# A DLRM tower on one NeuronCore: Gram forms mixed within each two fills, the first broadcast ids loaded by two queues, and a second one-hot chunk of ScalarE in the second pass

## The chip, the cores and the metric

The kernel runs on one core of a Trainium2 chip. The metric is device time in microseconds, the median of three runs; lower is better. The engines are named by their work: TensorE (PE in the rows, its weight loads PEld), VectorE (DVE), ScalarE (ACT), GpSimd (POOL) and SyncE (SP), which here only issues DMA transfers.

## What is computed

512 samples have a dense vector of 128 values and 26 ids, each into a table of its own with rows of 128 values (11 of 1000 rows, 6 of 1250, 8 of 12500 and one of 125000). Per sample, the 27 vectors give 351 pair products, and these with the dense vector (twice) go through three layers.

```python
e = jnp.stack([tbl_0[ids[:, 0]], ..., tbl_25[ids[:, 25]]], axis=1)
combined = jnp.concatenate([dense[:, None, :], e], axis=1)
interactions = jnp.einsum('bfd,bgd->bfg', combined, combined)
iu, ju = jnp.triu_indices(27, k=1)
z = jnp.concatenate([dense, interactions[:, iu, ju]], axis=1)
h = jnp.concatenate([z, dense], axis=1)
h = jnp.maximum(h @ W_top1 + b_top1, 0.0)
h = jnp.maximum(h @ W_top2 + b_top2, 0.0)
y = h @ W_top3
```

## The kernel before

The batch is four tiles of 128 samples. `feat` holds all 27 features as 128 values on the partitions, one column per sample and feature.

**Picking.** Twelve small tables are read by matmul. A table of 1000 rows is 8 chunks of 128 rows (the one of 1250 is 10). For each chunk a one-hot matrix says for each sample whether its id is this row; TensorE multiplies the chunk with it, once for the high part of the table (`table_hi`, made by ScalarE) and once for the remainder (`table_lo`, made by VectorE), and adds up in `picked_ps`. A *pass* does one group of tables: the first three passes have one table each, the others mostly two. The ids of a group come from HBM broadcast to all 128 partitions (`wanted`, three buffers). VectorE makes the one-hots of all chunks of a pass but the last, in a ring of six buffers, with one instruction each (L610). ScalarE makes the last one in two instructions: `measure` writes the distance of the id from the row number (L756), `mark` turns it into a one-hot (L766); its ring has two buffers. Between the one-hots VectorE makes the low parts (L615), half a table each (`make_pass_of_one`, `make_pass_of_two`). `pick_next` (L384) waits for a chunk's one-hot and, at the first and the middle chunk, for the low part.

**The start.** SP issues in order: `ids` (28 KB, for GpSimd's gathers), the two halves of the first table, the second table, the second group's ids, and so on. ScalarE issues the first broadcast ids, 256 KB, on its own queue (L806). TensorE runs ten warm-up matmuls (L522), and `pick_first` takes four high parts, then their four low parts, then the same for the other half.

**Gathering.** The other 14 features are gathered by GpSimd row by row, 56 indirect transfers (L355), in the order of tiles; TensorE transposes them four features at a time (L423) and VectorE or ScalarE copies them into `feat`.

**Gram fills.** A *fill* is the Gram matrix of 32 samples in one PSUM bank; a tile has four (`FILLS`), numbered k, and the banks alternate. There are two forms. *By sample* (L441): 32 matmuls of 27 x 27, each at one of four column positions, 32 apart. *Pair form* (L449): 16 matmuls of 64 x 54, each for two samples side by side, at one of two column positions; half of what it writes isn't used. Each matmul here leaves two records in the trace, and so does its weight load. Before, tiles 0 and 1 are by sample, tiles 2 and 3 in pair form (`TILES_BY_SAMPLE`). Behind each fill VectorE and ScalarE copy two quarters each from PSUM into `gram` (L662, L788), and a fill waits for the copies of the one two before it. When a tile's four fills are copied, DMA transfers (L286) move its blocks to the partitions where layer 1 wants them (`pairs`).

The order of TensorE's work is written out by hand (L520 to L597): all passes with the transposes in between, tiles 0 and 1 fill by fill (two at a time) between the chunks of the last two passes, then layers of one tile under the fills and transposes of the next; the four fills of tile 3 stand in a row.

## Time and profile before

| | us |
|---|---|
| median of 3 runs | 106.24 |
| lowest, highest | 106.12, 106.41 |
| profiled execution, its own time | 107.04 |
| its span | 105.2 |
| TensorE busy in the span | 99.2 (94%) |
| VectorE busy | 74.2 (70%) |
| ScalarE busy | 54.5 (52%) |
| GpSimd busy | 63.5 (60%) |
| granted TensorE clock | full in all 40 slices |

Busy times overlap each other. The span is the time from the first to the last instruction; the profiled execution's own time has 1.84 us around it. The number behind L is a line of the kernel above; lines of the changed kernel differ.

### The profile page before, as it was taken

The numbers are of one execution on the slowest core, as the hardware profiler recorded it, in microseconds if no ns is written. First come the engines' busy times: TensorE is split into PE (matmuls) and PEld (weight loads), VectorE is DVE, ScalarE is ACT, GpSimd is POOL, SyncE is SP. The second block draws the span as 40 slices with busy tenths as digits, with TensorE's granted clock in tenths as the row PEclk, the third lists the DMA queues.
The fourth block names the chain that finished last, engine by engine and source line by source line (L and its number), as shares of the span: only waits on it lengthen the run. The fifth ranks groups of instructions, "written<-read, shape, count | busy, mean of one in ns | idle before, by whom it ended". The sixth has DMA issues, their size and how long they took to land.

```text
span 105.2 us, 3166 instructions
## 1 busy us (share of the span) xinstructions
PE 99.2 (94%) x1304; PEld 86.9 (83%) x1304; DVE 74.2 (70%) x155; ACT 54.5 (52%) x96; POOL 63.5 (60%) x67
## 2 busy tenths in 40 slices
PE   3999999699999999999999979899999999999992
PEld 3976767588888789989987869799999999998980
DVE  4499999999799999999996427463647443752111
ACT  5287889992599945982756224412413202550140
POOL 3377787778877777887788777777777100006000
PEclk9999999999999999999999999999999999999999
DMA  2999999999941699921121233233322310002000
GB/s 53 221 364 402 396 388 392 386 383 343 335 145 50 145 353 413 345 63 45 45 56 45 61 92 88 57 73 83 74 57 61 83 34 6 0 6 54 21 0 1
DMA packets 7952, 16.36 MB, mean 155 GB/s; under 512 B 1933, under 2 KB 3969, under 8 KB 7938
## 3 DMA queue, kind: packets, MB, share of 16 engines
q1 hardware_dynamic: 5750, 12.15, 32.3%
q0 software_dynamic: 1888, 3.69, 13.0%
q10 hardware_dynamic: 300, 0.32, 1.6%
q8 instruction: 10, 0.16, 0.7%
q14 instruction: 4, 0.03, 0.1%
HBM read 15.37 MB, written 0.00 MB: 146 GB/s over the span
## 4 chain that ended last, share of the span: by engine, by line
PE 92%; DVE 3%; issue 2%; POOL 1%; ACT 0%; POOLq 0%; DVEq 0%
PE picked_ps L373 44%; PE picked_ps L488 9%; PE gram_ps L449 8%; PE gram_ps L441 7%; PE picked_ps L505 7%; PE transposed_ps L423 6%; PE gram_ps L522 4%; PE transposed_ps L517 2%; PE picked_ps L462 2%; PE gram_ps L488 1%; PE picked_ps L474 1%; DVE table_lo L615 1%; DVE onehot_dve L610 1%; PE gram_ps L474 0%; DVE distance L675 0%
## 5 line engine op out<-in xcount | busy, mean ns | idle before, releaser
L355 POOL DMA_INDIRECT rows<-tbl,ids_sb x56 | 60.8, 1086 | 19.6 <-issue 16.8
L373 PE MATMUL picked_ps<-onehot_dve,table_hi 128*128 128x512 f32 (+1 forms) x114 | 37.0, 350 | 1.1 <-DVE table_lo L615 0.9
L373 PE MATMUL picked_ps<-onehot_dve,table_lo 128*128 128x512 f32 (+1 forms) x114 | 35.6, 339 | 0.0
L610 DVE TENSOR_SCALAR onehot_dve<-wanted_sb,row_small 128x512 fp32r<-128x512 int32 (+1 forms) x63 | 31.6, 545 | 1.4 <-DMA wanted_sb<-pick_ids 1.3
L373 PEld LDWEIGHTS picked_ps<-onehot_dve,table_hi 128*128 128x128 f32 x114 | 21.5, 190 | 5.5 <-issue 1.7
L373 PEld LDWEIGHTS picked_ps<-onehot_dve,table_lo 128*128 128x128 f32 x114 | 21.4, 188 | 2.4 <-DVE table_lo L615 0.2
L662 DVE COPY tables_sb<-gram_ps 27x216 f32<-27x216 f32 x32 | 12.3, 383 | 9.6 <-PE gram_ps L441 6.4
L788 ACT COPY tables_sb<-gram_ps 27x216 f32<-27x216 f32 x32 | 10.7, 333 | 13.4 <-PE gram_ps L441 7.4
L615 DVE TENSOR_TENSOR table_lo<-tables_sb,table_hi 128x512 fp32r<-128x512 f32 (+1 forms) x24 | 16.5, 688 | 0.0
L739 ACT CAST table_hi<-tables_sb 128x1024 fp32r<-128x1024 f32 (+1 forms) x11 | 11.4, 1069 | 6.9 <-PE picked_ps L373 6.8
L777 ACT COPY feat<-picked_ps 128x512 f32<-128x512 f32 (+1 forms) x9 | 9.2, 1017 | 4.6 <-PE picked_ps L373 4.6
L488 PE MATMUL picked_ps<-wanted_sb,w_pairs_sb 128*128 128x128 f32 x84 | 10.7, 275 | 0.0
L488 PEld LDWEIGHTS picked_ps<-wanted_sb,w_pairs_sb 128*128 128x128 f32 x84 | 10.0, 192 | 0.0
L286 POOL DMA_DIRECT2D wanted_sb<-tables_sb x3 | 1.8, 610 | 12.9 <-DVE tables_sb L662 12.9
L441 PE MATMUL gram_ps<-feat 128*27 128x27 f32 x512 | 8.2, 193 | 1.2 <-issue 0.5
L441 PEld LDWEIGHTS gram_ps<-feat 128*27 128x27 f32 x512 | 6.5, 104 | 3.0 <-issue 2.1
L649 DVE COPY feat<-transposed_ps 128x512 f32<-128x512 f32 (+1 forms) x9 | 5.7, 630 | 4.6 <-PE transposed_ps L423 4.5
L795 ACT ACTIVATE tables_sb<-picked_ps,columns_sb 128x128 f32<-128x128 f32 x7 | 2.2, 365 | 12.2 <-PE picked_ps L488 12.2
L756 ACT ACTIVATE distance<-wanted_sb,row_small_negated 128x512 f32<-128x512 int32 (+1 forms) x9 | 7.4, 818 | 2.1 <-DMA wanted_sb<-pick_ids 2.1
L423 PE MATMUL transposed_ps<-identity,rows 128*128 128x128 f32 x56 | 8.4, 276 | 0.0
L449 PE MATMUL gram_ps<-feat 128*64 128x54 f32 x256 | 8.3, 223 | 0.0
L449 PEld LDWEIGHTS gram_ps<-feat 128*64 128x64 f32 x256 | 7.8, 138 | 0.5
(46 smaller groups left out, 93.0 us busy)
## 6 DMA issues: line engine op xcount, KB each, us to landing
tables_sb<-pick_tables SPq DMA_DIRECT2D x10, 512.0 KB, 5.8
wanted_sb<-pick_ids SPq DMA_DIRECT2D x4, 512.0 KB, 5.8
rows<-tbl,ids_sb POOLq DMA_INDIRECT x56, 5.0
wanted_sb<-pick_ids SPq DMA_DIRECT2D x3, 256.0 KB, 5.9
w_pairs_sb<-w_pairs SPq DMA_DIRECT2D x1, 768.0 KB, 8.3
tables_sb<-pick_tables SPq DMA_DIRECT2D x1, 640.0 KB, 8.0
tables_sb<-pick_tables SPq DMA_DIRECT2D x2, 256.0 KB, 4.4
w_dense_sb<-w_dense SPq DMA_DIRECT2D x1, 512.0 KB, 6.5
```

The costliest lines, as they stand in the source:

```text
L355: pool.indirect_dma_start(rows[t % (TILES - 1)][:, f, :], None, tables[f], bass.IndirectOffsetOnAxis(ap=ids_sb[:, t * NG + f:t * NG + f + ...
L373: last = nc.tensor.matmul(picked_ps[p % 2][:, a, 0:width], part[g % 2][:, a * n + c, :], onehot[:, a, 0:width], start=c == 0 and part is t ...
L423: last = nc.tensor.transpose(transposed_ps[m % T_BANKS][:, n, :], rows[t % (TILES - 1)][:, f, :], identity[:])
L441: last = nc.tensor.matmul(gram_ps[k % 2][QUAD * j:QUAD * j + NF, r * NF:(r + 1) * NF], sample, sample, start=True, stop=True, tile_positio ...
L449: last = nc.tensor.matmul(gram_ps[k % 2][2 * QUAD * half:2 * QUAD * (half + 1), r * 2 * NF:(r + 1) * 2 * NF], both.rearrange("p b f -> p ( ...
L488: last = nc.tensor.matmul(h1_products(m, n), w_pairs_sb[:, c, n * P:(n + 1) * P], pairs[:, c, samples_of(m)], start=False, stop=c == KC - ...
L610: dve.tensor_scalar(onehot_dve[m % DVE_RING][:, 0:n, 0:width], wanted[i][:, 0:n, samples], row_numbers(g)[:, c:c + 1], None, ALU.is_equal) ...
L615: dve.tensor_tensor(table_lo[g % 2][:, part, :], table[k % RAW][:, first:end, :], table_hi[g % 2][:, part, :].bitcast(F32), ALU.subtract). ...
L662: last = dve.tensor_copy(*gram_copy(t, k, j))
L739: nc.scalar.copy(table_hi[g % 2][:, part, :], table[k % RAW][:, 0:chunks(g), :]).then_inc(hi_made, 1)
L777: nc.scalar.copy(feat[:, samples, first:first + n], picked_ps[p % 2][:, 0:n, 0:width].rearrange("d a s -> d s a")).then_inc(picked_copied, 1)
L788: last = nc.scalar.copy(*gram_copy(t, k, j))
```

## The change

1. `by_sample(t, k)` replaces the tile number: fills 0 and 2 of each tile are by sample, 1 and 3 in pair form, except that fill 1 of tile 0 is by sample too. The copies take the form of their fill.
2. The first broadcast ids are split by partitions: ScalarE's queue loads partitions 0 to 63, SP's the others, ahead of everything else it issues. VectorE and ScalarE wait for both. VectorE makes five one-hots ahead of its first low part instead of four.
3. In the second pass ScalarE makes two one-hot chunks, so VectorE makes six instead of seven. The counters of ScalarE's one-hots now run by chunk, and a new semaphore says that the one which isn't the last of its pass has been used.

```diff
--- before.py
+++ after.py
@@ -31,6 +30,7 @@
 WANTED = 3
 DVE_RING = 6
 ACT_RING = 2
+PASSES_WITH_TWO_OF_ACT = (1,)
 
 COLUMN_BLOCKS = ((0, 4), (4, 4), (8, 4), (12, 4), (16, 4), (20, 2), (22, 2), (24, 2))
 CHUNK_BLOCKS = ((1, 4), (2, 3), (0, 5, 6, 7))
...
@@ -82,8 +82,20 @@
     def table_rows(k):
         return sum(MEDIUM_ROWS if n in MEDIUM else SMALL_ROWS for n in range(k)), P * chunks_of_table(k)
 
+    def act_chunks(p):
+        return 2 if p in PASSES_WITH_TWO_OF_ACT else 1
+
     def dve_chunks(p):
-        return chunks(passes[p][0]) - 1
+        return chunks(passes[p][0]) - act_chunks(p)
+
+    def act_number(p, i):
+        return sum(act_chunks(h) for h in range(p)) + i
+
+    def act_pass(m):
+        return next(p for p in range(PASSES) if m < act_number(p + 1, 0))
+
+    def is_last_of_pass(m):
+        return act_number(act_pass(m) + 1, 0) == m + 1
 
     def dve_number(p, c):
         return sum(dve_chunks(h) for h in range(p)) + c
...
@@ -94,6 +106,9 @@
     assert pick_tables.shape[0] == sum(table_rows(NP - 1))
 
     LAST = TILES - 1
+
+    def by_sample(t, k):
+        return k % 2 == 0 or (t == 0 and k == 1)
 
     def samples_of(t):
         return slice(t * P, (t + 1) * P)
...
@@ -302,11 +319,12 @@
                 if g >= WANTED:
 
                     sp.wait_ge(onehot_made_dve, dve_number(g - WANTED + 1, 0))
-                    sp.wait_ge(onehot_made_act, g - WANTED + 1)
+                    sp.wait_ge(onehot_made_act, act_number(g - WANTED + 1, 0))
                 n = len(groups[g])
                 sp.dma_start(wanted[g % WANTED][:, 0:n, :], pick_ids[groups[g][0]:groups[g][0] + n, :].unsqueeze(0).to_broadcast(
                     [P, n, B])).then_inc(wanted_loaded[g % WANTED], 16)
 
+            sp.dma_start(wanted[0][P // 2:P, 0, :], pick_ids[0:1, :].to_broadcast([P // 2, B])).then_inc(first_ids_loaded, 16)
             sp.dma_start(ids_sb[:], ids).then_inc(ids_loaded, 16)
             first_rows = pick_tables[0:P * SMALL_CHUNKS, :].rearrange("(p c) d -> p c d", p=P)
             half = SMALL_CHUNKS // 2
...
@@ -391,8 +409,9 @@
                     pe.wait_ge(onehot_made_dve, m + 1)
                     pick_chunk(p, c, onehot_dve[m % DVE_RING]).then_inc(onehot_used_dve, 1)
                 else:
-                    pe.wait_ge(onehot_made_act, p + 1)
-                    pick_chunk(p, c, onehot_act[p % ACT_RING]).then_inc(picked, 1)
+                    m = act_number(p, c - dve_chunks(p))
+                    pe.wait_ge(onehot_made_act, m + 1)
+                    pick_chunk(p, c, onehot_act[m % ACT_RING]).then_inc(picked if is_last_of_pass(m) else onehot_used_act, 1)
 
             def pick(p):
                 pick_begin(p)
...
@@ -434,7 +453,7 @@
 
                     pe.wait_ge(gram_copied_act, FILLS * t + k - 1)
                     pe.wait_ge(gram_copied_dve, FILLS * t + k - 1)
-                if t < TILES_BY_SAMPLE:
+                if by_sample(t, k):
                     for r in range(RUN):
                         for j in range(QUADS):
                             sample = feat[:, t * P + RUN * (QUADS * k + j) + r, 0:NF]
...
@@ -677,10 +696,11 @@
             dve.memset(feat[:, :, NF:PITCH], 0.0).then_inc(gaps_cleared, 1)
             dve.wait_ge(row_numbers_made, 2)
             half = SMALL_CHUNKS // 2
-            make_onehots(0, 0, half)
+            dve.wait_ge(first_ids_loaded, 16)
+            make_onehots(0, 0, half + 1)
             dve.wait_ge(hi_made, 1)
             low_part(0, 0, 0, 0, half)
-            make_onehots(0, half, half + 2)
+            make_onehots(0, half + 1, half + 2)
             dve.wait_ge(hi_made, 2)
             low_part(0, 0, 0, half, SMALL_CHUNKS)
             make_onehots(0, half + 2)
...
@@ -745,30 +765,37 @@
                 for a in range(len(groups[g])):
                     high_part(g, a)
 
-            def measure(p):
+            def measure(p, b=0):
                 g, samples = passes[p]
-                i, c, n, width = g % WANTED, chunks(g) - 1, len(groups[g]), samples.stop - samples.start
+                i, c, n, width = g % WANTED, dve_chunks(p) + b, len(groups[g]), samples.stop - samples.start
+                m = act_number(p, b)
                 negated = row_small_negated if chunks(g) == SMALL_CHUNKS else row_medium_negated
                 act.wait_ge(wanted_loaded[i], 16 * (g // WANTED + 1))
-                if p > 0:
-
-                    act.wait_ge(onehot_made_act, p)
+                if m > 0:
+
+                    act.wait_ge(onehot_made_act, m)
                 nc.scalar.activation(distance[:, 0:n, 0:width], wanted[i][:, 0:n, samples], ACT.Abs,
                                      bias=negated[:, c:c + 1]).then_inc(distance_made, 1)
 
-            def mark(p):
+            def mark(p, b=0):
                 g, samples = passes[p]
                 n, width = len(groups[g]), samples.stop - samples.start
-                if p >= ACT_RING:
-
-                    act.wait_ge(picked, p - ACT_RING + 1)
-                act.wait_ge(distance_made, p + 1)
-                nc.scalar.activation(onehot_act[p % ACT_RING][:, 0:n, 0:width], distance[:, 0:n, 0:width], ACT.Relu, bias=1.0,
+                m = act_number(p, b)
+                if m >= ACT_RING:
+
+                    earlier = m - ACT_RING
+                    if is_last_of_pass(earlier):
+                        act.wait_ge(picked, act_pass(earlier) + 1)
+                    else:
+                        act.wait_ge(onehot_used_act, sum(not is_last_of_pass(x) for x in range(earlier + 1)))
+                act.wait_ge(distance_made, m + 1)
+                nc.scalar.activation(onehot_act[m % ACT_RING][:, 0:n, 0:width], distance[:, 0:n, 0:width], ACT.Relu, bias=1.0,
                                      scale=-1.0).then_inc(onehot_made_act, 1)
 
             def make_onehot(p):
-                measure(p)
-                mark(p)
+                for b in range(act_chunks(p)):
+                    measure(p, b)
+                    mark(p, b)
 
             def copy_picked(p):
                 g, samples = passes[p]
...
@@ -803,11 +830,12 @@
                 samples = slice(samples_of(first).start, samples_of(last).stop)
                 nc.scalar.copy(y_row[:, samples], transposed_ps[1 - last // LAST][:].rearrange("p n s -> p (n s)")[0:1, samples]).then_inc(y_copied, 1)
 
-            nc.scalar.dma_start(wanted[0][:, 0, :], pick_ids[0:1, :].to_broadcast([P, B])).then_inc(wanted_loaded[0], 16)
+            nc.scalar.dma_start(wanted[0][0:P // 2, 0, :], pick_ids[0:1, :].to_broadcast([P // 2, B])).then_inc(wanted_loaded[0], 16)
             act.wait_ge(row_numbers_made, 2)
             nc.scalar.activation(row_small_negated[:], row_small[:], ACT.Copy, scale=-1.0).then_inc(rows_negated, 1)
             nc.scalar.activation(row_medium_negated[:], row_medium[:], ACT.Copy, scale=-1.0).then_inc(rows_negated, 1)
             act.wait_ge(rows_negated, 2)
+            act.wait_ge(first_ids_loaded, 16)
             measure(0)
             half = SMALL_CHUNKS // 2
             act.wait_ge(first_half_loaded, 16)
```

VectorE at the start, from its first one-hots (L610, in the changed kernel L629) and low parts (L615, L634) on. Before:

```order
L610 TENSOR_SCALAR onehot_dve<-wanted_sb,row_small 128x512 x4
L615 TENSOR_TENSOR table_lo<-tables_sb,table_hi 128x512
L610 TENSOR_SCALAR onehot_dve<-wanted_sb,row_small 128x512 x2
L615 TENSOR_TENSOR table_lo<-tables_sb,table_hi 128x512
L610 TENSOR_SCALAR onehot_dve<-wanted_sb,row_small 128x512 x2
L615 TENSOR_TENSOR table_lo<-tables_sb,table_hi 128x512
L610 TENSOR_SCALAR onehot_dve<-wanted_sb,row_small 128x512 x2
L615 TENSOR_TENSOR table_lo<-tables_sb,table_hi 128x512
L610 TENSOR_SCALAR onehot_dve<-wanted_sb,row_small 128x512 x5
```

After:

```order
L629 TENSOR_SCALAR onehot_dve<-wanted_sb,row_small 128x512 x5
L634 TENSOR_TENSOR table_lo<-tables_sb,table_hi 128x512
L629 TENSOR_SCALAR onehot_dve<-wanted_sb,row_small 128x512
L634 TENSOR_TENSOR table_lo<-tables_sb,table_hi 128x512
L629 TENSOR_SCALAR onehot_dve<-wanted_sb,row_small 128x512 x2
L634 TENSOR_TENSOR table_lo<-tables_sb,table_hi 128x512
L629 TENSOR_SCALAR onehot_dve<-wanted_sb,row_small 128x512 x2
L634 TENSOR_TENSOR table_lo<-tables_sb,table_hi 128x512
L629 TENSOR_SCALAR onehot_dve<-wanted_sb,row_small 128x512 x4
```

One one-hot of the first pass has moved ahead of the first low part, and the run behind the second pass's low parts has four instead of five.

ScalarE from the second table's high part on (`table_hi`), with what each waits for. Before:

```order
L739 CAST table_hi<-tables_sb 128x1024 [waits table_loaded1]
L756 ACTIVATE distance<-wanted_sb,row_small_negated 128x512 [waits onehot_made_act,wanted_loaded1]
L766 ACTIVATE onehot_act<-distance 128x512 [waits distance_made]
L739 CAST table_hi<-tables_sb 128x1024 [waits table_loaded2,picked]
L777 COPY feat<-picked_ps 128x512 [waits picked]
L756 ACTIVATE distance<-wanted_sb,row_small_negated 128x512 [waits onehot_made_act,wanted_loaded2]
L766 ACTIVATE onehot_act<-distance 128x512 [waits distance_made,picked]
```

After:

```order
L759 CAST table_hi<-tables_sb 128x1024 [waits table_loaded1]
L777 ACTIVATE distance<-wanted_sb,row_small_negated 128x512 [waits onehot_made_act,wanted_loaded1]
L792 ACTIVATE onehot_act<-distance 128x512 [waits distance_made]
L777 ACTIVATE distance<-wanted_sb,row_small_negated 128x512 [waits onehot_made_act,wanted_loaded1]
L792 ACTIVATE onehot_act<-distance 128x512 [waits distance_made,picked]
L759 CAST table_hi<-tables_sb 128x1024 [waits table_loaded2,picked]
L804 COPY feat<-picked_ps 128x512 [waits picked]
L777 ACTIVATE distance<-wanted_sb,row_small_negated 128x512 [waits onehot_made_act,wanted_loaded2]
L792 ACTIVATE onehot_act<-distance 128x512 [waits distance_made,onehot_used_act]
```

A second distance and mark stand ahead of the third table's high part, and the mark waits for the first pass.

TensorE at the first two fills of tile 1. Before:

```order
L373 MATMUL picked_ps<-onehot_dve,table_lo 128x256
L441 MATMUL gram_ps<-feat 27x27 [waits dense_copied,gaps_cleared,picked_copied,gram_copied_act,picked_copied_dve,gram_copied_dve,evacuated_act,evacuated_dve]
L441 MATMUL gram_ps<-feat 27x27 x31
L441 MATMUL gram_ps<-feat 27x27 [waits gram_copied_dve,gram_copied_act]
L441 MATMUL gram_ps<-feat 27x27 x31
L423 MATMUL transposed_ps<-identity,rows 128x128 [waits gathered2_0,evacuated_act]
```

After:

```order
L391 MATMUL picked_ps<-onehot_dve,table_lo 128x256
L460 MATMUL gram_ps<-feat 27x27 [waits dense_copied,gaps_cleared,picked_copied,gram_copied_act,picked_copied_dve,gram_copied_dve,evacuated_act,evacuated_dve]
L460 MATMUL gram_ps<-feat 27x27 x31
L468 MATMUL gram_ps<-feat 64x54 [waits gram_copied_dve,gram_copied_act]
L468 MATMUL gram_ps<-feat 64x54 x15
L442 MATMUL transposed_ps<-identity,rows 128x128 [waits gathered2_0,evacuated_act]
```

The second of the two fills has gone from 32 matmuls of 27 x 27 to 16 of 64 x 54; what they wait for is the same.

## Rows read from the trace of the kernel before

**Rows 1.** Page, part 4: share of the chain that ended last, by engine
```profile
PE 92%; DVE 3%; issue 2%; POOL 1%; ACT 0%; POOLq 0%; DVEq 0%
```

**Rows 2.** Chain piece by piece, at the start: start us, us, what
```profile
8.57 0.49 DVE onehot_dve L610
...
19.78 7.71 PE picked_ps L373 x32
```

**Rows 3.** Timeline of VectorE, first passes: start us, us, then [idle before <-releaser]
```profile
4.89 1.76 DVE L610 TENSOR_SCALAR onehot_dve<-wanted_sb,row_small 128x512 fp32r<-128x512 int32 x4 [1.34 <-DMA wanted_sb<-pick_ids]
...
11.36 2.06 DVE L610 TENSOR_SCALAR onehot_dve<-wanted_sb,row_small 128x512 fp32r<-128x512 int32 x5
```

**Rows 4.** Timeline of ScalarE, second pass
```profile
8.58 0.72 ACT L756 ACTIVATE distance<-wanted_sb,row_small_negated 128x512 f32<-128x512 int32 x1
9.33 0.63 ACT L766 ACTIVATE onehot_act<-distance 128x512 fp32r<-128x512 f32 x1
10.80 1.05 ACT L739 CAST table_hi<-tables_sb 128x1024 fp32r<-128x1024 f32 x1 [0.83 <-PE picked_ps L373]
```

**Rows 5.** Timeline of TensorE, first matmul of the fourth pass
```profile
19.78 0.47 PE L373 MATMUL picked_ps<-onehot_dve,table_hi 128*128 128x512 f32 x1 [0.86 <-DVE table_lo L615]
```

**Rows 6.** DMA issues of the first 3 us: KB each, us to landing
```profile
wanted_sb<-pick_ids ACTq DMA_DIRECT2D x1, 256.0 KB, 4.0
ids_sb<-ids SPq DMA_DIRECT2D x1, 28.0 KB, 3.4
...
wanted_sb<-pick_ids SPq DMA_DIRECT2D x1, 256.0 KB, 5.9
```

**Rows 7.** Timeline of SP's issues
```profile
0.75 0.41 SPq L310 DMA_DIRECT2D ids_sb<-ids  x1
1.22 0.41 SPq L313 DMA_DIRECT2D tables_sb<-pick_tables  x1
...
2.62 0.43 SPq L307 DMA_DIRECT2D wanted_sb<-pick_ids  x1
```

**Rows 8.** Windows: us, busy by engine (x instructions), PEclk, DMA share, GB/s
```profile
4.80:19.78 14.98, 14.00 (x59) 10.32 (x59) 14.89 (x32) 13.08 (x17) 11.93 (x11) 1.00 1.02 386
...
51.98:53.71 1.73, 1.66 (x130) 1.41 (x129) 1.70 (x5) 0.80 (x3) 1.43 (x2) 1.00 0.14 38
55.79:57.66 1.87, 1.70 (x129) 1.44 (x128) 1.10 (x3) 1.69 (x3) 1.56 (x2) 1.00 0.11 26
59.74:62.73 2.99, 2.30 (x130) 1.83 (x129) 0.76 (x2) 0.66 (x2) 2.32 (x3) 1.00 0.33 83
65.20:67.73 2.53, 2.24 (x129) 1.84 (x128) 1.47 (x4) 1.30 (x3) 1.92 (x3) 1.00 0.27 64
73.39:75.39 2.00, 2.00 (x65) 1.94 (x64) 1.38 (x4) 0.95 (x4) 1.53 (x2) 1.00 0.37 92
...
89.10:93.23 4.13, 4.08 (x129) 3.92 (x128) 2.92 (x8) 2.32 (x8) 0.00 (x0) 1.00 0.00 0
```

**Rows 9.** Timeline of TensorE's weight loads, first two fills of tile 1
```profile
59.74 0.65 PEld L441 LDWEIGHTS gram_ps<-feat 128*27 128x27 f32 x54
60.63 0.42 PEld L441 LDWEIGHTS gram_ps<-feat 128*27 128x27 f32 x32 [0.24 <-issue]
61.52 0.16 PEld L441 LDWEIGHTS gram_ps<-feat 128*27 128x27 f32 x5 [0.47 <-issue]
```

**Rows 10.** Timeline of ScalarE, first Gram copies of tile 1
```profile
61.92 0.67 ACT L788 COPY tables_sb<-gram_ps 27x216 f32<-27x216 f32 x2 [3.16 <-PE gram_ps L441]
```

**Rows 11.** Last gather, its landing, and the last transposes
```profile
81.06 0.94 POOL L355 DMA_INDIRECT rows<-tbl,ids_sb  x1 [0.30 <-issue]
...
rows<-tbl,ids_sb POOLq DMA_INDIRECT x4, 2.6
...
87.90 0.38 PE L423 MATMUL transposed_ps<-identity,rows 128*128 128x128 f32 x2
```

**Rows 12.** Timeline of TensorE's weight loads, last tile's first pair products
```profile
97.07 0.52 PEld L488 LDWEIGHTS gram_ps<-wanted_sb,w_pairs_sb 128*128 128x128 f32 x4 [0.22 <-DMA wanted_sb<-tables_sb]
```

5 lines of the change are left out of this document (3 added, 2 removed).

## The prediction

> **What bounds the kernel now.** I first read the shares of busy time and the chain of waits on the page, then the chain piece by piece, then each place where the chain leaves TensorE. TensorE holds 92% of the chain, VectorE 3% and "issue" 2% [rows 1]. So a gain needs less TensorE time on the chain, or one of its few pauses to shrink. There are two kinds of pauses.
>
> The first is the start. The chain goes over VectorE at 8.57 and comes back to stay on TensorE at 19.78 [rows 2]. The row of TensorE at 19.78 shows what ended the pause: 0.86 us for `table_lo` of VectorE [rows 5]. In the stretch 4.80 to 19.78 VectorE is busy 14.89 of 14.98 us, TensorE 14.00 [rows 8]. So until 19.78 VectorE sets the pace: what its first one-hot waits for, and how much it has to do. Behind it the chain is TensorE's own work (7.71 us of matmuls and on), so time won before 19.78 is kept.
>
> The second is the Gram fills, in windows of two each [rows 8]. Two by-sample fills take 1.73 and 1.87 in tile 0, but 2.99 and 2.53 in tile 1, though they are the same 128 matmul records; two pair fills take 2.00, and the four of tile 3 take 4.13, or 1.03 each. The pauses inside tile 1 are put down to "issue", the longest 0.47 us before 61.52 [rows 9], and no other engine is named. So a by-sample fill costs 0.87 when it runs freely and a pair fill 1.00, but many by-sample fills close together stall.
>
> **Part 1, the second ScalarE chunk.** VectorE loses one one-hot of 512 ids in the second pass: 2.06 / 5 = 0.41 us [rows 3], in the stretch where it sets the pace. ScalarE gains a distance and a mark, started 0.75 apart, 1.35 us of work [rows 4]. The distance fits in its idle 0.83 us before 10.80. The mark needs the first pass picked, which is what ends that idle time, so it goes ahead of the next `make_high` and moves it by 0.63 minus what the first pass ends earlier: from 10.80 to about 11.1, done near 12.2. VectorE wants that table behind the five one-hots begun at 11.36, so near 13.4 now and 12.6 then, and 0.4 us of slack is left and I cost it at nothing. If that cover goes, each 0.1 us of ScalarE is 0.1 us of the chain. `load_wanted(4)` on SP now waits for two marks of ScalarE, the later near 11.7; VectorE's own last one-hot of that pass, which it waits for too, is no earlier. Gain: 0.41.
>
> **Part 2, the first ids by two queues.** Now 256 KB go on ScalarE's queue and land 4.0 us after their issue [rows 6]; VectorE begins at 4.89 after waiting 1.34 [rows 3]. After, each queue brings 128 KB, and on SP they stand ahead of `ids` and the table halves, each of which is issued 0.47 later (the step from 0.75 to 1.22) [rows 7]. I expect the ids 0.5 to 1.0 us earlier, since nothing but them is at the head of either queue. Not all of it counts. The second pass's ids, issued at 2.62, land 5.9 later at 8.52 [rows 6, 7], and VectorE uses them at 8.98 (0.41 behind 8.57), so it can be at most 0.46 earlier there. At the other end, if all of SP's loads land 0.47 later, they land just when they are used, and the part gives nothing; a loss of at most 0.47 is possible if the table halves behind them hold `table_hi`. Bounds −0.47 to +0.46; I take +0.35, since the bytes ahead of those loads are the same 284 KB in either order. The rows say that much by themselves: `ids`, only 28 KB, took 3.4 us beside the broadcast of 4.0 on the other queue [rows 6], so the two queues were sharing something. The Trainium skill (DMA: Bandwidth & Descriptors, Issuing engines are not separate DMA queues) says that all queues run on the same 16 DMA engines and interleave, and that a second issuer saves only issue time. By it alone the sum of this part would be zero; the gain that I expect comes from the order within the queues, not from a second path.
>
> The fifth one-hot ahead of the first low part moves work, it adds none: the low part comes 0.41 later relative to VectorE's start, and the 0.5 us or more of an earlier start pays for that. What TensorE does ahead of that is its warm-up. `ids` later by up to 0.47 moves GpSimd's 56 gathers. The last one is issued at 81.06 and lands 2.6 later, at 83.7, and its transposes run at 87.90 [rows 11]: 4.2 us of slack, against 2.4 of gain and 0.47 of delay. Gain: 0.35.
>
> **Part 3, the fills.** By-sample fills go from 8 to 9, pair fills from 8 to 7. A mixed pair of fills without a stall is 0.87 + 1.00 = 1.87.
> - Tile 0: the first two stay 1.73; the others go from 1.87 to 1.87. Nothing.
> - Tile 1: 2.99 + 2.53 = 5.52 now, 3.74 free of stalls. Upper end 1.78. I take 1.3: half of the dense records are still there.
> - Tile 2: about 4.01 to 3.74, at most 0.27; I take 0.1, since these tiles now hold by-sample fills that can stall.
> - Tile 3: 4.13 to 3.74, at most 0.39; I take 0.2. The third fill waits for the copies of the first, which then end at about 0.87 and 0.67 of ScalarE [rows 10], VectorE's little later, well ahead of 1.87.
>
> The copies don't change in size. Behind the last fill, the transfers of its blocks are as late as TensorE itself (TensorE waits 0.22 for them at 97.07 [rows 12]), and both follow the last fill, so the gain of tile 3 is kept. Gain: 1.6, with ends 0 (the stalls move with the by-sample fills, below) and 2.4 (1.78 + 0.27 + 0.39).
>
> **Sum.** 0.41 + 0.35 + 1.6 = 2.36 in the profiled execution: 107.04 to 104.7, of which the span 105.2 to 102.8. The median of the runs is 106.24, 0.80 below the profiled one. Some of tile 1's stall may belong to the profiling: the semaphore of its first fill reached ScalarE only at 61.92 [rows 10], while the last of that fill's 64 weight loads (54 from 59.74, ten more from 60.63) is recorded near 60.8 [rows 9]. So I take 0.35 off: 2.0 us, and the forecast is **104.2**.
>
> **Rivals.**
> - *Stalls follow the by-sample fills.* For: they appear only there. Against: tile 0 has four in a row with little of it. Then tile 1 keeps half of its 1.9 us of stall (5.52 less 1.73 and 1.87), and tiles 2 and 3 get what they lacked; part 3 gives about 0 and the start 0.76: 105.5. Chance 0.15.
> - *The start gives nothing, or only the 0.41 is lost again in later landings.* For: table halves and the second ids land within 0.5 us of their use. Then 1.6 − 0.35 is left: 105.0. Chance 0.10.
> - *All of it comes.* 0.87 at the start and 2.2 at the fills, against 106.24: 103.2. Chance 0.13.
> - *Slower: each change of form costs a pause.* Between fills of unlike form TensorE changes from four column tiles to two; the change adds one such place in tile 0, two in each of tiles 1 and 2, three in tile 3, 8 in all. The longest pause in the rows is 0.47 [rows 9]; 8 of them are 3.8 us, against 0.76 + 2.4 of gain: 106.9. The mechanism decides the sign from 0.39 us each. Against: the windows of tile 0 contain the entry from full-width matmuls and still average 0.87 a fill [rows 8]. Chance 0.04. The Trainium skill (TensorEngine Tiling (Array Packing), Key Properties) states that changing the tiling mode drains TensorE, which speaks against part 3; no row here prices a change between these two forms.
> - *No effect:* the issue stall is in the profile alone and the start is hidden. 106.2, chance 0.03.
>
> **Numbers.** The forecast has 0.55, with its own range 103.6 to 104.8. The range of 8 in 10 goes on into the cases at both sides: 103.1 to 105.5. A measurement of this kernel can tell about 0.3%, 0.3 us, from no change. The four cases of gain hold 0.93, of which I give 0.01 to slower for what isn't listed: faster 0.92, same 0.03, slower 0.05.
>
> **What would show it.** Right: VectorE's first one-hot near 4.0 instead of 4.89; TensorE's pause ahead of the fourth pass ends near 19.0 instead of 19.78; mixed windows of about 1.9 us in tiles 1 to 3, and few "issue" pauses. Wrong at the start: VectorE waits for the second ids, or for `table_hi`, near 8.5 or 12.6. Wrong at the fills: pauses at the change of form, or windows of 2.3 us and more in tiles 2 and 3. A wait of transposes for gathers near 80 would also break it.

## The result and the profile after

The changed kernel takes 107.68 us in the median (107.29 to 108.71, four runs) beside 106.32 (106.12 to 107.12, four runs) of the kernel before: a ratio of 1.0144, 95% interval 1.0090 to 1.0198. It is slower, by 1.4%; 104.2 was forecast. Here and below a ratio is to the kernel before, run beside it, with its 95% interval, and it leaves out the executions of either kernel that took over 1.5% more than that kernel's fastest. The profiled executions are closer than the medians, 107.29 beside 107.04 (spans 105.5 and 105.2): the one of before is 0.72 above its median, the one of the changed kernel 0.39 below. So the traces show where the forecast gains stayed away; of the 1.36 between the medians they hold 0.25.

**The start.** The chain piece by piece of the changed kernel (start us, us, what):

```profile
0.75 3.84 DMA wanted_sb<-pick_ids
...
20.26 7.70 PE picked_ps L391 x32
```

VectorE's timeline (start us, us, instructions, idle before), to be held against [rows 3]:

```profile
4.72 2.16 DVE L629 TENSOR_SCALAR onehot_dve<-wanted_sb,row_small 128x512 fp32r<-128x512 int32 x5 [1.18 <-DMA wanted_sb<-pick_ids]
...
9.83 0.49 DVE L629 TENSOR_SCALAR onehot_dve<-wanted_sb,row_small 128x512 fp32r<-128x512 int32 x1 [0.86 <-DMA wanted_sb<-pick_ids]
...
12.22 1.67 DVE L629 TENSOR_SCALAR onehot_dve<-wanted_sb,row_small 128x512 fp32r<-128x512 int32 x4
```

SP's issues [rows 7], and landings (KB each, us from issue to landing) [rows 6]:

```profile
0.74 0.58 SPq L327 DMA_DIRECT2D wanted_sb<-pick_ids  x1
1.39 0.57 SPq L328 DMA_DIRECT2D ids_sb<-ids  x1
...
3.42 0.70 SPq L324 DMA_DIRECT2D wanted_sb<-pick_ids  x1
```
```profile
wanted_sb<-pick_ids SPq DMA_DIRECT2D x1, 128.0 KB, 2.9
wanted_sb<-pick_ids ACTq DMA_DIRECT2D x1, 128.0 KB, 3.8
...
wanted_sb<-pick_ids SPq DMA_DIRECT2D x1, 256.0 KB, 6.4
```

VectorE begins 0.17 us earlier (4.72 for 4.89), not 0.5 to 1.0: the half on ScalarE's queue lands 3.8 us after its issue began, and all 256 KB took 4.0 before. Even the 0.17 is no gain of the split: in the 15 traces of this study that load the first ids whole (the kernel before and runs below), VectorE begins anywhere from 4.48 to 5.16. Then VectorE stands 0.86 us for the second ids, a wait that was not there. They are issued at 3.42 instead of 2.62 and land at 9.82 instead of 8.52. The run of four one-hots behind the second pass's low parts is 0.39 shorter than the five of before, and still the fourth pass begins at 20.26 instead of 19.78 [rows 5].

**The fills.** Windows of the changed kernel over the same fills, columns as in [rows 8]:

```profile
52.42:54.22 1.80, 1.73 (x130) 1.49 (x129) 1.77 (x5) 0.81 (x3) 1.50 (x2) 1.00 0.16 46
56.18:57.90 1.72, 1.72 (x97) 1.65 (x96) 1.11 (x4) 1.58 (x3) 1.42 (x2) 1.00 0.16 38
59.95:62.24 2.29, 2.17 (x98) 1.86 (x97) 0.76 (x2) 0.66 (x2) 1.68 (x3) 1.00 0.36 90
64.65:67.20 2.55, 2.39 (x98) 1.99 (x97) 0.49 (x2) 1.11 (x3) 1.94 (x3) 1.00 0.19 52
72.85:75.20 2.35, 2.19 (x97) 1.85 (x96) 1.16 (x4) 0.83 (x4) 1.75 (x2) 1.00 0.33 82
...
88.67:93.50 4.83, 3.71 (x194) 3.41 (x193) 2.93 (x8) 2.27 (x8) 0.00 (x0) 1.00 0.04 7
```

Tile 1 gives back 0.7 (2.98 to 2.27; the other two fills 2.54 to 2.55), tile 2 nothing, and tile 3 takes 0.7 more. Two mixed fills without a pause take 1.74. (The windows shown are set by hand and differ by up to 0.07 us from the table below.) TensorE's weight loads in tile 3:

```profile
88.67 0.63 PEld L460 LDWEIGHTS gram_ps<-feat 128*27 128x27 f32 x64
89.34 1.01 PEld L468 LDWEIGHTS gram_ps<-feat 128*64 128x64 f32 x32
90.41 0.53 PEld L460 LDWEIGHTS gram_ps<-feat 128*27 128x27 f32 x53
92.17 0.19 PEld L460 LDWEIGHTS gram_ps<-feat 128*27 128x27 f32 x11 [1.23 <-issue]
```

The changes of form cost little: from by sample to pair form the last load ends at 89.30 and the next begins at 89.34, and back it is 90.35 and 90.41. The pause stands inside a by-sample fill, 53 weight loads in.

A table of all fills, in us from a fill's first weight load to the first one behind it (counted from the traces; s by sample, p pair form). The kernels stand in the order of the text; the first column of numbers is the start of the fourth pass:

```
                       4th pass | tile 0     | tile 1     | tile 2     | tile 3 | sum of fills
forms of before                 | ss    ss   | ss    ss   | pp    pp   | pppp
before                    19.78 | 1.73  1.87 | 2.98  2.54 | 2.01  2.01 | 4.13   | 17.3
split and five first      20.73 | 1.73  1.48 | 2.87  2.73 | 2.01  2.01 | 4.13   | 17.0
ScalarE chunk             19.60 | 1.73  1.48 | 2.84  2.62 | 2.01  2.01 | 4.13   | 16.8
forms of the change             | ss    sp   | sp    sp   | sp    sp   | spsp
changed kernel            20.26 | 1.73  1.74 | 2.27  2.55 | 2.38  1.74 | 4.80   | 17.2
fills alone               19.67 | 1.74  1.76 | 2.28  1.89 | 3.28  1.95 | 4.25   | 17.2
fills and ScalarE chunk    19.2 | 1.73  2.17 | 2.20  2.25 | 2.55  1.83 | 4.52   | 17.3
without early moves, before's  | 1.73  1.48 | 2.37  2.09 | 2.01  2.01 | 4.13   | 15.8
without early moves, mixed     | 1.74  2.16 | 1.83  1.74 | 1.75  1.75 | 4.57   | 15.5
```

Each row is one profiled execution. Two of the same kernel (the ScalarE chunk, traced again) differ by 0.3 us in tile 1 (2.84 + 2.62 and 2.51 + 2.64), so differences of that size between rows mean little.

### The profile page after: what moved, and what is told of

Read it like the earlier page. It is cut to its first block, busy times and chain, and to the rows that moved or that the text cites. A ratio compares the mean times of both kernels' runs of the same rounds, so it can differ in the third digit from the quotient of the medians.

```text
span 105.5 us, 3234 instructions
## 1 busy us (share of the span) xinstructions
PE 98.4 (93%) x1336; PEld 85.9 (81%) x1336; DVE 74.0 (70%) x154; ACT 55.6 (53%) x98; POOL 63.7 (60%) x67
## 4 chain that ended last, share of the span: by engine, by line
PE 86%; DVE 5%; DMA 4%; issue 2%; ACT 0%; DVEq 0%
PE picked_ps L391 43%; PE picked_ps L507 9%; PE gram_ps L468 8%; PE picked_ps L524 7%; PE gram_ps L460 7%; PE transposed_ps L442 6%; DMA wanted_sb<-pick_ids 4%; DVE onehot_dve L629 3%; DVE table_lo L634 2%; PE transposed_ps L536 2%; PE picked_ps L481 2%; PE gram_ps L507 1%; PE picked_ps L493 1%; PE gram_ps L493 0%; DVE distance L694 0%
## 5 line engine op out<-in xcount | busy, mean ns | idle before, releaser
L391 PE MATMUL picked_ps<-onehot_dve,table_hi 128*128 128x512 f32 (+1 forms) x113 | 36.2, 348 | 1.4 <-DVE table_lo L634 1.1
L629 DVE TENSOR_SCALAR onehot_dve<-wanted_sb,row_small 128x512 fp32r<-128x512 int32 (+1 forms) x62 | 31.4, 549 | 2.0 <-DMA wanted_sb<-pick_ids 2.0
L634 DVE TENSOR_TENSOR table_lo<-tables_sb,table_hi 128x512 fp32r<-128x512 f32 (+1 forms) x24 | 16.5, 689 | 0.0
L777 ACT ACTIVATE distance<-wanted_sb,row_small_negated 128x512 f32<-128x512 int32 (+1 forms) x10 | 8.1, 810 | 2.1 <-DMA wanted_sb<-pick_ids 2.0
L792 ACT ACTIVATE onehot_act<-distance 128x512 fp32r<-128x512 f32 (+1 forms) x11 | 7.8, 710 | 0.9
## 6 DMA issues: line engine op xcount, KB each, us to landing
tables_sb<-pick_tables SPq DMA_DIRECT2D x1, 640.0 KB, 10.3
```

Of the source, the lines that this page charges most:

```text
L391: last = nc.tensor.matmul(picked_ps[p % 2][:, a, 0:width], part[g % 2][:, a * n + c, :], onehot[:, a, 0:width], start=c == 0 and part is t ...
L629: dve.tensor_scalar(onehot_dve[m % DVE_RING][:, 0:n, 0:width], wanted[i][:, 0:n, samples], row_numbers(g)[:, c:c + 1], None, ALU.is_equal) ...
L634: dve.tensor_tensor(table_lo[g % 2][:, part, :], table[k % RAW][:, first:end, :], table_hi[g % 2][:, part, :].bitcast(F32), ALU.subtract). ...
```

## The experiments

### The parts one by one

Each of the first four keeps one or two of the parts (`by_sample`, the first ids' load with the five one-hots, the second chunk); the rest is as before. The two lines below switch two of the parts off; where the third is off, the lines of the load and of the one-hots are those of before.

```diff
-PASSES_WITH_TWO_OF_ACT = (1,)
+PASSES_WITH_TWO_OF_ACT = ()
-        return k % 2 == 0 or (t == 0 and k == 1)
+        return t < 2
```

*Fills alone.* 

> The fills mixed alone; ids and one-hots as before. In the profile after the change all fills together take 17.3 us as before: tile 1 is 0.7 us shorter, tile 3 is 0.7 longer by one pause of 1.12 us. Theory A (the split of the first ids is the loss, the fills are neutral): within 0.4 us of the kernel before, and a start as before, first matmul of the fourth pass at 19.8. Theory B (the fills are the loss, their pauses move and vary by run): 0.7 to 1.4 us slower, with an issue pause of about 1 us in a by-sample fill of tile 2 or 3. My own prediction had 1.25 us faster.

Measured: ratio 1.0079 (1.0037 to 1.0121). The fills sum to 17.2 (17.3 before); only their pauses stand elsewhere, the longest in tile 2 (3.28 for two fills). No gain of 1.6.

*The split and the five one-hots.* 

> The split of the first ids and the fifth one-hot ahead of the first low part, alone. Theory A: the second table and the second pass's ids land 0.9 and 1.3 us late again (near 8.4 and 9.8), VectorE waits about 0.9 us for them, and without the ScalarE chunk the fourth pass starts near 20.7; 0.8 to 1.3 us slower. Theory B: within 0.4 us of the kernel before, with those loads landing near 7.6 and 8.5. My prediction had 0.35 us faster.

Measured: 1.0112 (1.0069 to 1.0155). The wait is that of the changed kernel:

```profile
9.90 0.48 DVE L629 TENSOR_SCALAR onehot_dve<-wanted_sb,row_small 128x512 fp32r<-128x512 int32 x1 [0.84 <-DMA wanted_sb<-pick_ids]
```

*The ScalarE chunk alone.* 

> The second ScalarE chunk in the second pass alone. Both theories: VectorE has 0.41 us less to do where it sets the pace, so the fourth pass starts near 19.4 and the time is 0.3 to 0.5 us shorter. A third theory (the mark delays the third table's high part, and that holds VectorE): a wait for table_hi near 13 us, and no gain.

Measured: 0.9925 (0.9887 to 0.9963), and with the same kernel once more, later, 0.9954 (0.9921 to 0.9988): 0.5 to 0.8 us.

*Fills and ScalarE chunk.* 

> The change without the split of the ids. Theory A: 0.2 to 0.8 us faster than before, all of the loss gone. Theory B: 0.3 to 1.0 us slower.

Measured: 0.9939 (0.9901 to 0.9978), no better than the chunk alone. So beside the chunk the fills cost 0.0014 of the ratio, not the 0.0079 that they cost alone, and the changed kernel (1.0144), which differs from this one by the split and the five one-hots, is 2.1% slower than it (1.1% to 3.0% by the ends of the intervals), about twice what they cost alone. The fourth pass begins 1.05 us later (20.26 for 19.21); the rest, about 1.1 us, no trace shows.

### Why the split loses

*Something small ahead of SP's loads.* The 4 KB load `columns` goes first on SP; nothing else changes.

```diff
+            sp.dma_start(columns_sb[:], columns).then_inc(weights_loaded, 16)
             sp.dma_start(ids_sb[:], ids).then_inc(ids_loaded, 16)
```

> The kernel before, but SP issues the 4 KB load of the columns first instead of among the weights. It shifts every other issue of SP by one step (0.47 us) and adds almost no bytes. In the changed kernel the second table is issued 0.79 us later and lands 0.89 later, the second ids are issued 0.80 later and land 1.3 later. Theory A1 (the later issue is what makes them late): here they land 0.4 to 0.7 us later than before, at 8.0 and 9.0, and VectorE waits for the second ids. Theory A2 (the DMA engines had a backlog, and what made them late is the 128 KB that moved ahead and a lower rate of moving): they land within 0.2 us of before, 7.6 and 8.5.

Measured: 1.0162 (1.0073 to 1.0252), two runs. SP and VectorE in this kernel:

```profile
2.62 0.75 SPq L315 DMA_DIRECT2D tables_sb<-pick_tables  x1
3.42 0.60 SPq L324 DMA_DIRECT2D wanted_sb<-pick_ids  x1
```
```profile
10.33 0.53 DVE L628 TENSOR_SCALAR onehot_dve<-wanted_sb,row_small 128x512 fp32r<-128x512 int32 x1 [1.39 <-DMA wanted_sb<-pick_ids]
```

The 4 KB are next to nothing beside the loads that follow. The second ids are issued at 3.42 as in the changed kernel, and land at 10.3. An issue ahead of the others is enough for the loss, without a split. Of the 0.80 us, 0.48 is the step of the added issue; the rest is the issue of the second table, which took 0.75 here and 0.43 before. In the traces with SP's issues in the order of before, the second ids land at 8.2 to 9.2; with one more ahead of them, at 9.8, 9.9 and 10.3.

*Both halves on ScalarE's queue*, so SP's line is as before.

```diff
-            nc.scalar.dma_start(wanted[0][:, 0, :], ...).then_inc(wanted_loaded[0], 16)
+            nc.scalar.dma_start(wanted[0][0:P // 2, 0, :], ...).then_inc(wanted_loaded[0], 16)
+            nc.scalar.dma_start(wanted[0][P // 2:P, 0, :], ...).then_inc(first_ids_loaded, 16)
```

> The kernel before, with the first ids as two loads of 64 partitions, both issued by ScalarE. SP's queue is as before. Theory A1: SP's loads land as before (7.6, 8.5), the ids land near 4.8, the time is within 0.3 us of before. Theory A3 (loads of 64 partitions are slow to issue, 0.58 to 0.61 us instead of 0.41): both issues take about 0.6 us. Theory A4 (two queues that issue at the same time slow each other): they take 0.4 when SP's issues beside them do.

Measured: 1.0111 (1.0014 to 1.0208), two runs. ScalarE's issues:

```profile
0.75 0.59 ACTq L832 DMA_DIRECT2D wanted_sb<-pick_ids  x1
1.37 0.61 ACTq L833 DMA_DIRECT2D wanted_sb<-pick_ids  x1
```

A 64-partition half takes about 0.6 us to issue on either queue, where the whole load takes 0.41 at the same place. VectorE begins at 6.39, 1.5 later than with one load. So two halves on one queue bring the ids later than one load does, and in the change the second queue only makes up for it. The time of this run is no clean price of that, since TensorE's clock fell too. Windows (columns as in [rows 8], the clock before the DMA share):

```profile
8.00:10.00 2.00, 2.00 (x6) 1.54 (x5) 2.00 (x6) 2.00 (x4) 1.61 (x2) 0.53 1.03 385
10.00:13.00 3.00, 3.00 (x11) 2.42 (x10) 3.00 (x8) 0.85 (x2) 2.39 (x3) 0.75 1.04 391
```

TensorE had stood 2.09 us ahead of its first picking matmul at 7.66. The granted clock of 0.53 is near the lower of its two levels (1.2 of 2.4 GHz); in the kernel before it is 1.00 in both windows.

*Five one-hots first, without the split.* `make_onehots(0, 0, half + 1)` alone. 

> The kernel before with the fifth one-hot ahead of the first low part, and the first ids loaded as before. Theory A (all of the loss at the start is the loads): the first low part is 0.4 us later, TensorE's first four low-part matmuls start near 7.7 instead of 7.34, and the pass after has its work sooner; within 0.3 us of before. Theory A5 (the new order takes part in the loss): 0.4 us slower.

Measured: 0.9982 (0.9936 to 1.0027), nothing. The loss of this part is the split's.

*The other way round: the gathers' ids behind the second ids, with the ScalarE chunk.*

```diff
-            sp.dma_start(ids_sb[:], ids).then_inc(ids_loaded, 16)
...
             load_table(1)
             load_wanted(1)
+            sp.dma_start(ids_sb[:], ids).then_inc(ids_loaded, 16)
```

> The second ScalarE chunk, and SP issues the ids of the gathers behind the second pass's ids instead of first, so that the table halves, the second table and the second ids are each issued one step (0.47 us) sooner. Theory A1 (issue time decides): they land 0.4 to 1.3 us sooner, VectorE never waits for them, GpSimd's gathers start near 6.4 instead of 4.45 and stay hidden; the fourth pass starts at 19.0 to 19.4, and the time is 0 to 0.5 us below that of the ScalarE chunk alone, ratio to before 0.987 to 0.993. If the gathers are the limit: transposes wait for gathers, and the ratio is above 0.995.

Measured: 1.0108 (1.0048 to 1.0169), a miss. The waits of TensorE in this kernel say why:

```profile
19.24 0.65 PE L441 MATMUL transposed_ps<-identity,rows 128*128 128x128 f32 x4 [0.83 <-DMA rows<-tbl,ids_sb]
```
```profile
45.97 0.63 PE L441 MATMUL transposed_ps<-identity,rows 128*128 128x128 f32 x4 [1.30 <-DMA rows<-tbl,ids_sb]
```
```profile
52.30 0.41 PE L441 MATMUL transposed_ps<-identity,rows 128*128 128x128 f32 x2 [0.70 <-DMA rows<-tbl,ids_sb]
```

Its `ids` are issued 1.87 us later and land 5.8 after that, so the first gather starts at 8.74 instead of 4.45, and 2.8 us of waits stand at transposes. My slack of 4.2 us was that of the last gather [rows 11]; early ones have much less.

### What the pauses in the fills are

*Tile 3 in pair form, the rest mixed, with the ScalarE chunk.* `return t < LAST and (k % 2 == 0 or (t == 0 and k == 1))`. 

> The second ScalarE chunk and mixed fills in tiles 0 to 2, tile 3 all in pair form as before; the first ids as before. All four profiles with mixed fills in tile 3 show one pause of 0.8 to 1.3 us at the same weight load of its third fill. Theory F1 (that pause is what the fills lose): it is gone, the four fills of tile 3 take 4.1 us, the gain of tile 1 is kept, and the time is 1.0 to 1.6 us below the kernel before (ratio 0.985 to 0.991). Theory F2 (the pause moves to tile 2 or elsewhere): ratio 0.992 to 1.0, like the ScalarE chunk alone.

Measured: 1.0013 (0.9966 to 1.0059). Tile 3 is free of pauses (4.13), but the time isn't lower. In this trace the first two fills of tile 2 take 3.76, with pauses of 0.61 and 0.52, and all fills 17.95.

*Mixed fills, TensorE's stream 128 records longer* (38 small matmuls in the warm-up in place of six). 

> The fills mixed alone, and TensorE's stream made 128 records longer at its very start: 38 tiny warm-up matmuls (8 columns, 8 weights) take the place of six large ones, in about the same time. Nothing else moves. Theory P (the pause in tile 3 is a refill of the instruction stream, at a fixed distance from the stream's start): the pause near 91 us moves 128 records earlier in the work, into a pair fill or ahead of the fills, and shrinks below 0.5 us; pauses of the other tiles move too; 0.4 to 1.0 us faster than the mixed fills without the shift. Theory Q (it comes from that fill itself, its copies or the change of form): it stays at the 53rd weight load of that fill with 0.8 us or more.

Measured: 1.0016 (0.9964 to 1.0067), some 0.7 us under the fills alone, with intervals that just overlap. TensorE's weight loads in tile 3, and in tile 2's first two fills:

```profile
90.50 0.63 PEld L460 LDWEIGHTS gram_ps<-feat 128*27 128x27 f32 x64
91.53 1.04 PEld L468 LDWEIGHTS gram_ps<-feat 128*64 128x64 f32 x32 [0.39 <-ACT tables_sb L816]
```
```profile
73.70 0.33 PEld L468 LDWEIGHTS gram_ps<-feat 128*64 128x64 f32 x7 [0.39 <-issue]
74.42 0.60 PEld L468 LDWEIGHTS gram_ps<-feat 128*64 128x64 f32 x10 [0.38 <-issue]
```

The pause 53 loads into tile 3's third fill is gone. What is left there, ahead of the fourth fill, is a wait for the copies of the second, and the four fills take 3.87: without pauses the copies bound them, and mixing gains 0.26 on the 4.13 of pair form. The same fill with the same copies no longer pauses in its middle, so the place in the stream matters. In tile 2 it doesn't: these two fills take 3.33, where they took 3.28 in the fills alone, and the two longest pauses stand 158 and 173 records into them, where they stood 138 and 147 in, though the stream is 128 records longer. So there are two kinds of pauses.

*Without the block transfers of tiles 0 and 1*, and the waits for them (this leaves work out; layer 1 reads stale blocks there), once with the fills of before and once mixed.

```diff
-            for t in range(TILES):
+            for t in range(TILES // 2, TILES):
                 sp.wait_ge(gram_copied_act, FILLS * (t + 1))
```

> The kernel before without the block transfers of tiles 0 and 1 (SP's 16 transfers from gram to pairs), and without TensorE's waits for them; layer 1 of these tiles reads what lies there, so that work is left out. These transfers run from 58.9 to about 67 and from 68.8 to about 76, and the by-sample windows that are slow (2.98 and 2.54 us in tile 1) lie under them, those of tile 0 (1.73, 1.87) don't. Theory D (the many small pauses of TensorE come from these transfers): both windows of tile 1 take 1.7 to 1.9. Theory E (they come from the rate at which by-sample fills use up the instruction stream): they stay at 2.4 to 3.0.

> The fills mixed alone, with the same 16 transfers and waits left out. With the transfers the windows of two fills take 2.3 and 1.9 in tile 1, 3.3 and 1.95 in tile 2. Theory D: 1.75 each, four times. Theory E: the first of tile 2 stays above 2.3. The single pause in the third fill of tile 3, where no such transfer runs, stays by both (0.4 to 1.2 us).

Measured: 0.9894 (0.9806 to 0.9983) and 0.9887 (0.9801 to 0.9973), two runs each. The windows of the mixed one, tiles 1 to 3:

```profile
59.78:61.61 1.83, 1.83 (x98) 1.73 (x97) 0.76 (x2) 0.66 (x2) 1.52 (x2) 1.00 0.26 72
64.03:65.77 1.74, 1.74 (x98) 1.64 (x97) 0.76 (x2) 1.27 (x3) 1.44 (x2) 1.00 0.18 49
71.42:73.17 1.75, 1.75 (x98) 1.65 (x97) 1.37 (x4) 0.94 (x4) 1.45 (x2) 1.00 0.24 73
75.16:76.91 1.75, 1.75 (x98) 1.65 (x97) 1.25 (x4) 0.66 (x2) 1.45 (x2) 1.00 0.28 70
86.63:91.20 4.57, 3.68 (x194) 3.38 (x193) 2.92 (x8) 2.26 (x8) 0.00 (x0) 1.00 0.03 7
```

Tiles 1 and 2 are here what I had forecast for them, 1.74 to 1.83 in place of 1.74 to 2.55. With these transfers and the waits for them gone, nearly all short pauses are gone, in either form; the long ones stay, in tile 3 above all. Yet no gain of mixing over the fills of before shows even so: 105.06 and 105.14.

*Where the long ones stand.* I numbered the records of TensorE in each trace (weight loads, matmuls and the waits between them), and looked where the pauses inside fills stand. One place comes back at a fixed step. The table lists every pause of 0.28 us or more at this place in the kernels without a longer stream, start to start, with the transfer of instructions (16 KB each, the "q8 instruction" row of the DMA view) that began last before. It is my count, not a view:

```
kernel                       records before  pause us  transfer began / ended, us before the pause's end
before                                  960      0.34   2.27 / 1.40
fills and ScalarE chunk                 960      0.42   2.25 / 1.37
mixed, without early moves              960      0.41   2.52 / 1.64
small load first                        960      0.28   2.75 / 1.55
small load first                       1216      0.56   2.75 / 1.43
ScalarE chunk                          1216      0.37   2.76 / 1.47
the same again                         1216      0.66   2.81 / 1.45
five first                             1216      0.62   2.31 / 1.44
ids later                              1216      0.44   2.74 / 1.49
before's fills, without early moves    1216      0.91   3.02 / 1.58
before's fills, without early moves    1472      0.35   2.23 / 1.25
changed kernel                         2496      1.31   2.70 / 1.30
fills alone                            2496      0.75   2.18 / 1.22
fills and ScalarE chunk                2496      1.03   2.45 / 1.37
mixed, without early moves             2496      1.08   2.45 / 1.26
```

Every number in the second column is 64 short of a multiple of 256 (to within one record, by how the first is counted), in 10 kernels with different orders and starts. Pauses off this step exist too: up to 0.61 us in tiles 1 and 2 while the block transfers of tiles 0 and 1 run, the 0.47 at 61.52 of [rows 9] among them. Where no such transfer runs, none off the step and inside a fill is over 0.29. These are the short ones.

Each trace has about one transfer of 16 KB for 256 records, or 64 bytes a record, and every pause of the table ends 2.2 to 3.0 us behind the start of one. What decides is how early it began. I took the transfers in order, one for each place, the first for 448. That gives 163 crossings in the 18 traces. In the 13 where the transfer had begun 0.95 to 2.15 us before TensorE came to the place, a pause follows each time, 0.34 to 1.39 us. In the 25 with 2.2 to 2.7 us there is anything from none to 0.56. In the 125 with more than that, the longest is 0.23. So the reading is: TensorE has used up its instructions before the next block has come. By-sample work goes through 256 records in 1.74 us, less than the block needs; in pair form 128 records take 2.01 us, 256 take 4.0, and no pause at this place is seen in it.

*A test of this.* The kernel without early moves and before's fills, with some small matmuls in the warm-up in place of large ones: the stream is 16 records longer in the one, 48 in the other. (I had taken 30 and 87, from the run with 38 small ones; and the 3.9 us in the expectations for the kernel without the shift are 4.46 in the table above.)

```diff
-WARM_UP = 10
+WARM_UP = 9
+SMALL_WARM_UP = 5
...
+            for _ in range(SMALL_WARM_UP):
+                nc.tensor.matmul(gram_ps[0][0:8, 0:8], identity[:, 0:8], identity[:, 0:8], start=True, stop=True)
```

> Leaves out the block transfers of tiles 0 and 1 and the waits for them, as e9 did, and adds five small matmuls to TensorE's warm-up in place of one large one, so the rest of TensorE's stream stands about 30 instructions later. Theory I (an instruction load of 256 instructions is not there when TensorE, at 6.8 ns a record in by-sample fills, has used up the one before): in e9 the two long pauses stood at records 1215 and 1471 of TensorE's stream, 80 and 37 records into the first and the second two fills of tile 1, 0.91 and 0.35 us. Now they should stand about 50 and 7 records into them: the first at 0.3 to 0.8 us, the second under 0.1. Sum of tile 1's two windows 3.2 to 3.6 us against 3.9. Rival (the pauses belong to the dense fills themselves, or to the semaphores of the copies): same places in the fills, 80 and 37 records in, and same sizes.

> As the run before, with fourteen small matmuls in place of two large ones, so that the stream stands about 87 instructions later. Theory I: the pause that stood 80 records into tile 1's first two fills now falls just before them and is gone; the next boundary, 256 records on, falls near the end of these fills (record 235 to 256 of 256) and costs 0.8 us or more, since the load is started inside the fills; the same again about 200 records into the second two fills. Sum of tile 1's windows 4.5 to 5.3 us, more than e9's 3.9. Rival: pauses at 80 and 37 records in as before, sum 3.9.

Measured: with 16 records, tile 1's windows are 1.74 and 1.75, free of long pauses (3.50 together, beside 4.46 in the kernel without the shift); the time is 104.81 (two runs). This is neither theory's forecast: the two places still lie in these fills, 62 and 19 records in, and no pause stands there. Their transfers had begun 2.34 and 2.99 us before, instead of 2.10 and 1.89. With 48 records, TensorE's weight loads:

```profile
63.37 0.19 PEld L391 LDWEIGHTS picked_ps<-onehot_dve,table_lo 128*128 128x128 f32 x1 [0.43 <-issue]
...
64.15 1.59 PEld L460 LDWEIGHTS gram_ps<-feat 128*27 128x27 f32 x122
67.03 0.14 PEld L460 LDWEIGHTS gram_ps<-feat 128*27 128x27 f32 x6 [1.29 <-issue]
```

The pause in the second two fills of tile 1 is now 122 loads in, near their end, and the largest of all (1.39 start to start); before it stand 1728 records, again 64 short of a multiple of 256. Its transfer had begun only 0.95 us before. Its window is 3.06 us for the same work that took 1.75 with 32 records fewer, and the faster of its two runs took 106.52, beside 104.54 and 105.08. The one in the first two fills is gone (1.74), but by luck: the expectation had the place ahead of these fills, by a shift of 87; with 48 it lies 30 records into them, and its transfer had begun 2.52 us before. The next, expected near the end of these fills, fell into the picking behind them (the row at 63.37). So a long pause stands only where the record count puts it, but whether one stands there hangs on when the transfer began, and what sets that isn't shown.

*What a good place is worth in the best kernel.* The ScalarE chunk again, and the same with the small shift.

> The second ScalarE chunk alone, the same kernel as e3, as the base for the next run on the same chip. Both theories: 0.990 to 0.996 of the kernel before.

> The second ScalarE chunk and five small warm-up matmuls in place of one large one, everything else as in the kernel before. Theory I: the pauses at the boundaries of instruction loads in tiles 0 and 1 (by-sample fills) stand 30 instructions earlier in the fills and are 0.1 to 0.3 us shorter each, 0.2 to 0.7 us in all: 0.3 to 0.6 us under the run before; the pauses beside the block transfers stay. Rival (position means nothing): the same time as the run before, within 0.2 us.

Measured: 0.9954 (0.9921 to 0.9988) and 0.9976 (0.9945 to 1.0008). The shift saves 0.4 us of windows in tile 1 (2.09 + 2.65 for 2.51 + 2.64), hardly more than two traces of one kernel differ, and no time: the rival's number came true. With the block transfers in place the short pauses go on.

## Why the prediction was wrong

- *What bounds the kernel*: right. VectorE sets the pace to the fourth pass, and TensorE holds the chain behind it. But start and fills don't add up strictly: the kernel with both halves on one queue began its fourth pass at 21.20 and had lost little of it at the end (span 105.0), since its fills happened to take 1.5 us less.
- *Part 1, +0.41*: right. Alone it gives 0.5 to 0.8 us by the ratios (intervals from 0.1 to 1.2). From VectorE's first one-hot to the fourth pass it is 14.8 to 15.4 us in the seven traces with its work and loads as before, and 14.5 to 15.0 in the five with the chunk and no other change there; the middle values are 0.45 apart.
- *Part 2, +0.35, bounds -0.47 to +0.46*: wrong, also outside its bounds: -1.2 us by the ratio of the split alone (0.7 to 1.6). The gain had one source, first ids that land 0.5 to 1.0 us earlier, and they landed no earlier. And the step that failed is "since the bytes ahead of those loads are the same 284 KB in either order". It isn't bytes: a load of 4 KB did the same harm. What counts is how many issues stand ahead, and how long they take. The issues at 0.74 and 1.39 also took 0.58 and 0.57 instead of 0.41, so the second ids were issued 0.80 later, not 0.47, and they landed 1.30 later (1.8 with the small load). My bound of 0.47 was one issue step, carried one to one to the landing; the slack it ran into was 0.46. The wait for the second ids, named in the prediction as a sign of being wrong at the start, is what came. The half on ScalarE's queue landed 3.8 after its issue, hardly sooner than the whole. The rule cited from the Trainium skill (DMA: Bandwidth & Descriptors, Issuing engines are not separate DMA queues) gave zero for this part and was nearer than I: a second issuer brought no second path.
- *Part 3, +1.6, ends 0 and 2.4*: wrong, 0 by the sum of windows and -0.8 us (-0.4 to -1.3) by the ratio of the fills alone (beside the chunk only 0.15). The step that failed is "half of the dense records are still there", which took tile 1's pauses for a property of long dense stretches. The runs showed two things in its place. The long pauses stand where TensorE crosses a block of 256 instructions inside by-sample work; with by-sample fills in every tile one such place came to lie in tile 3, where pair form had had none (1.31 us in place of my gain of 0.2; without a pause the gain is 0.26, bounded by the fourth fill's wait for the copies of the second, which the prediction left out). The short ones stand beside the block transfers of tiles 0 and 1, which run under tiles 1 and 2; taking these away freed tiles 1 and 2. The prices of a fill were off as well: 0.87 for a free by-sample fill was read from windows with a pause or a wait in them. Two that run freely take 1.48 to 1.50, or 0.74 each (second window of tile 0 in seven of the kernels), so mixing makes such a window longer, 1.74; in tile 1, undisturbed, both forms take 1.74 or 1.75. Pair form was priced right (2.01 for two), and 2.01 to 1.74 is what mixing gains in tile 2 where nothing disturbs it.
- *Taking 0.35 off for profiling*: not tested.
- *Rivals*: "stalls follow the by-sample fills" was the right one in kind, and its 105.5 held a start that gave 0.76; with the start as measured (0.41 less 1.2) it would have said 107.0. "The start gives nothing" named the right wait, the second ids, with only the 0.41 as its price. The changed kernel is slower, as one rival said, but not by its mechanism: "each change of form costs a pause" came out at 106.9, and no long pause stands at a change of form. The Trainium skill's drain at a change of tiling mode (TensorEngine Tiling (Array Packing), Key Properties) isn't visible in these rows: 0.04 us stand between the loads one way and 0.06 the other.
- *How much is shown.* Shown: the ratios, the wait for the second ids and that an issue ahead brings it, the places of the long pauses, that they come when the transfer of instructions began late, and that the short ones go with the early block transfers (and the waits for them, which the same edit took out). Argued, though no trace speaks against it: that the missing instructions are what TensorE waits for in the long ones. The Trainium skill (Runtime: NRT & Kernel Launch, Instruction fetch mechanics) says that TensorE's instructions come in blocks of 16 KB and that the cost of crossing one is "mostly hidden"; the block size agrees with the 256 records here, and the pauses of up to 1.31 us in these fills don't agree with "mostly hidden". Open: what sets the start of those transfers, how block transfers hold up TensorE, and why the parts don't add up in pairs. Of the ratio's 0.0144 the parts alone give 0.0116 (0.0079 + 0.0112 - 0.0075); but the fills cost less beside the chunk than alone, and the split more beside both.

The best kernel of the study that leaves nothing out is the one before with only the second ScalarE chunk: 105.77 and 105.85 us, faster than both.

## What to carry to other kernels

A load that is put first on a queue is paid by the first load behind it that somebody waits for: count issues and their durations, and look for the landing with the least slack, not at bytes. A pause inside a stretch of short instructions on one engine needn't be a price of that form; number the records, look whether it comes back at a fixed step and when the transfer of instructions before it began, and expect it to turn up in the next dense stretch when the order changes. Before moving a stream of transfers or a stage, ask for the slack of the earliest user, not of the last.
